# Splitting the first attention weights on ScalarE and VectorE, and multiplying x by V for two batches in two column halves

### Which function is being tuned?

```python
U, _ = jnp.linalg.qr(P)                       # P: 288 x 64
R = expm(A(silu(cond) @ W.T + b))             # A: skew, 64 x 64 for each batch
z = jnp.einsum('btn,nd->btd', x, U)
z_rot = jnp.einsum('btd,bde->bte', z, R)
x = x + jnp.einsum('btd,nd->btn', z_rot - z, U)
# then three layers of attention and MLP; the first one's W_qkv and W_proj
# are the weights that this stage splits into a high and a low f16 part
```

### What does the change do?

The split of the first attention weights leaves GpSimd. ScalarE writes the high parts (a copy with scale 256) after its work in steps 52, 55 and 58; VectorE writes the low parts in six half-width operations inside the loop of the inverse and after it. The product of x and V is taken for two batches together: the even one writes rows 64 to 127 of its PSUM bank and the odd one rows 0 to 63 of the other. For this the first 64 channels of an odd batch's transposed x must lie in the upper half of xz, so four more matmuls with the identity are issued for each odd batch beside its transposes, and the two parts of L change places for odd batches.

```diff
--- before.py
+++ after.py
@@ -125,12 +125,7 @@
     load_rows(sp, v[:, :, 3 * C:4 * C], io[f"proj_w{l}"], T["s_raw"])
 
 
-def split_attention_weights(pool, T, s_hi, n, s_done):
-
-    W, view = T["w_att"], by_chunk(T["staging"])
-    for k in range(2):
-        split(pool, view[:, k, :], W[0][:, 0, k, :], W[0][:, 1, k, :], ALL, s_hi, n + k, s_done)
-    split(pool, view[0:KCH[2], 2, :], W[1][:], W[1][LOW_W, :], LOW_W, s_hi, n + 2, s_done)
+WEIGHTS_STEP = 52
 
 
 SKEW_AT, XT_AT, HORNER_AT, SQUARES_AT = 4, 13, 22, 34
@@ -157,6 +152,8 @@
         at[HORNER_AT + n].append(("horner", n))
     for n in range(NSQ):
         at[SQUARES_AT + n].append(("square", n))
+    for k in range(3):
+        at[WEIGHTS_STEP + 3 * k].append(("weights", k))
     return at
 
 
@@ -252,6 +249,13 @@
         SIDE = side_work()
         HALVES = (slice(0, D0), slice(D0, 2 * D0))
 
+        def weights(k):
+
+            raw, (whole, rest) = by_chunk(T["staging"]), T["w_att"]
+            if k < 2:
+                return raw[:, k, :], whole[:, 0, k, :], whole[:, 1, k, :], ALL
+            return raw[0:KCH[2], 2, :], rest[:], rest[LOW_W, :], LOW_W
+
         def pieces(i):
 
             off, end = i * D0 - i * (i + 1) // 2, (i + 1) * D0 - (i + 1) * (i + 2) // 2
@@ -339,8 +343,6 @@
                         pool.wait_ge(s_tp, 2 * l)
                     pool.tensor_copy(mrep[:, half, :, :], mrow[0:64, half, C - CR:C].unsqueeze(1)
                                      .to_broadcast([64, 3, CR])).then_inc(s_rep, 1)
-            pool.wait_ge(T["s_raw"], T["raw_count"])
-            split_attention_weights(pool, T, s_whi, 0, s_wlo)
 
         @block.scalar
         def _(act):
@@ -355,7 +357,8 @@
                     act.wait_ge(s_xt, n + 1)
                     act.activation(xT[:, c, tokens(b, 0, NTOK)], bank[5 + n % 2][0:KC, :], ACT.Copy).then_inc(s_xT, 1)
                     if c == 0:
-                        act.activation(xz[0:D0, tokens(b, 0, NTOK)], bank[5 + n % 2][0:D0, :], ACT.Copy).then_inc(s_xT, 1)
+                        at, src = HALVES[b % 2], bank[4 if b % 2 else 5 + n % 2]
+                        act.activation(xz[at, tokens(b, 0, NTOK)], src[at, :], ACT.Copy).then_inc(s_xT, 1)
                 elif what[0] == "turn":
                     l, half = what[1:]
                     act.wait_ge(s_tp, 2 * l + half + 1)
@@ -364,6 +367,10 @@
                         for c, rows in ((slice(0, 2), 128), (slice(2, 3), KCH[2])):
                             a = act.activation(mods[0:rows, l, n, c, :], turned[n % 2][0:rows, n, c, :], ACT.Identity, bias=float(n % 2))
                     a.then_inc(s_md, 1)
+                elif what[0] == "weights":
+                    src, hi, lo, of = weights(what[1])
+                    act.wait_ge(T["s_raw"], T["raw_count"])
+                    act.activation(hi, src, ACT.Copy, scale=WS).then_inc(s_whi, 1)
 
             for k in range(D0):
                 if k:
@@ -377,7 +384,8 @@
 
             for b in range(B):
                 act.wait_ge(s_zp, b + 1)
-                act.activation(xz[D0:128, tokens(b, 0, NTOK)], bank[6 + b % 2][D0:128, :], ACT.Copy).then_inc(s_z, 1)
+                at = HALVES[1 - b % 2]
+                act.activation(xz[at, tokens(b, 0, NTOK)], bank[6 + b % 2][at, :], ACT.Copy).then_inc(s_z, 1)
             for b in range(0, B, 2):
                 act.wait_ge(s_fp, b + 1)
                 act.activation(Hf[:, b, :], bank[3 + b % 2][:, 0:C], ACT.Copy).then_inc(s_F[0], 1)
@@ -415,6 +423,10 @@
                         pe.wait_ge(s_xT, n - 1 + (n - 2) // NK + 1)
                     for t in range(NT):
                         mm = pe.transpose(bank[5 + n % 2][0:KC, t * 128:(t + 1) * 128], X[:, b * NT + t, c * KC:(c + 1) * KC], ident[:])
+                    if b % 2 and c == 0:
+                        for t in range(NT):
+                            mm = pe.matmul(bank[4][D0:128, t * 128:(t + 1) * 128], X[:, b * NT + t, 0:D0], ident[:],
+                                           start=True, stop=True)
                     mm.then_inc(s_xt, 1)
                 elif what[0] == "mods":
                     l, r, c = what[1:]
@@ -461,6 +473,8 @@
                 elif what[0] == "horner":
                     n = what[1]
                     pe.wait_ge(s_h, n + 1)
+                    if n == 0:
+                        pe.wait_ge(s_xT, (NK + 1) * B)
                     for b in range(HB):
                         for h in HALVES:
                             mm = pe.matmul(bank[4][h, b * D0:(b + 1) * D0], A[h, 1, b, :], hor[h, n % 2, b, :],
@@ -489,15 +503,17 @@
                 for what in SIDE[k]:
                     side(what)
 
-            def x_times_v(b, cs):
-                if cs[0] == 0:
-                    pe.wait_ge(s_xT, (NK + 1) * (b + 1))
-                    if b >= 2:
-                        pe.wait_ge(s_z, b - 1)
-                for c in cs:
-                    mm = pe.matmul(bank[6 + b % 2][D0:128, :], Vn[:, c, :], xT[:, c, tokens(b, 0, NTOK)], start=(c == 0), stop=(c == NK - 1))
-                if cs[-1] == NK - 1:
-                    mm.then_inc(s_zp, 1)
+            def x_times_v(q, c):
+
+                if c == 0:
+                    pe.wait_ge(s_xT, (NK + 1) * (2 * q + 2))
+                    if q:
+                        pe.wait_ge(s_z, 2)
+                for b in (2 * q, 2 * q + 1):
+                    mm = pe.matmul(bank[6 + b % 2][HALVES[1 - b % 2], :], Vn[:, c, :], xT[:, c, tokens(b, 0, NTOK)],
+                                   start=(c == 0), stop=(c == NK - 1))
+                    if c == NK - 1:
+                        mm.then_inc(s_zp, 1)
 
             pe.wait_ge(s_X, 1)
             pe.transpose(bank[2][0:D0, 0:D0], Xn[:, 0, 0, :], ident[0:D0, 0:D0]).then_inc(s_XT, 1)
@@ -515,27 +531,24 @@
                 if n == 0:
                     pe.wait_ge(s_vn, 1)
                 if n >= 1:
-                    x_times_v((2 * n - 2) // 3, ((2 * n - 2) % 3,))
+                    x_times_v((n - 1) // NK, (n - 1) % NK)
                 pe.wait_ge(s_X, n + 3)
                 pe.wait_ge(s_PT, n + 1)
                 pe.matmul(bank[5][0:D0, 0:D0], Xn[:, (n + 1) % 2, 0, :], PT[:, n % 2, :], start=True, stop=True).then_inc(s_xr, 1)
-                if n >= 1:
-                    x_times_v((2 * n - 1) // 3, ((2 * n - 1) % 3,))
-            x_times_v(2, (2,))
 
             pe.wait_ge(s_Tt, 1)
             pe.matmul(bank[2][0:D0, 0:D0], Tt[:], VT[:, 0:D0], start=True, stop=True)
             pe.matmul(bank[2][0:D0, D0:2 * D0], VT[:, 0:D0], Tt[:], start=True, stop=True).then_inc(s_yp, 1)
-            x_times_v(3, (0,))
+            x_times_v(1, 1)
             pe.wait_ge(s_Y, 1)
             pe.matmul(bank[5][0:D0, 0:C], Y[:, 0, :], VT[:], start=True, stop=True).then_inc(s_up2, 1)
             for b in range(B):
                 mm = pe.matmul(bank[4][0:D0, b * D0:(b + 1) * D0], Rm[:, b, :], Y[:, 1, :], start=True, stop=True)
             mm.then_inc(s_lp, 1)
-            x_times_v(3, (1, 2))
+            x_times_v(1, 2)
 
             pe.wait_ge(s_UT, 1)
-            pe.wait_ge(s_L, 1)
+            pe.wait_ge(s_L, 2)
             for b in range(B):
                 if b >= 2:
                     pe.wait_ge(s_F[b % 2], 1)
@@ -644,6 +657,13 @@
                                                    bank[4][:, i * HB * D0:(i + 1) * HB * D0].rearrange("p (b j) -> p b j", b=HB))
                     last.then_inc(s_R, 1)
 
+            def weights_low(n):
+
+                k, half = n // 2, slice(n % 2 * 2 * C, (n % 2 + 1) * 2 * C)
+                src, hi, lo, of = weights(k)
+                dve.wait_ge(s_whi, k + 1)
+                dve.scalar_tensor_tensor(lo[:, half], src[of, half], WS, hi[of, half], ALU.mult, ALU.subtract).then_inc(s_wlo, 1)
+
             for k in range(D0):
                 step(k)
                 for what in SIDE[k]:
@@ -676,20 +696,25 @@
                 if n == 2:
                     for h, src in enumerate((R[0:D0], R2[:])):
                         for b in range(HB):
-                            dve.tensor_tensor(L[:, HB * h + b, 0, :], src[:, 1, b, :], eyeB[0:D0, b, :], ALU.subtract)
+                            dve.tensor_tensor(L[:, HB * h + b, b % 2, :], src[:, 1, b, :], eyeB[0:D0, b, :], ALU.subtract)
                 dve.wait_ge(s_xr, n + 1)
                 dve.wait_ge(s_PT, n + 1)
                 dve.tensor_tensor(PT[:, (n + 1) % 2, :], bank[5][0:D0, 0:D0], PT[:, n % 2, :], ALU.add).then_inc(s_PT, 1)
+                if n >= 1:
+                    weights_low(n - 1)
             dve.wait_ge(s_PT, 6)
             dve.tensor_scalar(Tt[:], PT[:, 1, :], ccol[:, 0:1], None, ALU.mult).then_inc(s_Tt, 1)
+            weights_low(4)
             dve.wait_ge(s_yp, 1)
             dve.tensor_copy(Y[:], bank[2][0:D0, 0:2 * D0].rearrange("p (i j) -> p i j", i=2)).then_inc(s_Y, 1)
+            weights_low(5)
             dve.wait_ge(s_up2, 1)
```

(5 more changed lines are left out.)

### What does the profiler show before the change?

One profiled execution on the slowest core, in us unless ns is written; L12 is line 12 of the kernel. 1 busy time (PEld: TensorE's weight loads), 2 busy tenths in 40 slices (PEclk: granted clock), 3 DMA queues, 4 the chain that ended last, 5 costly groups with the idle time before them and its releaser, 6 DMA issues. The chain is left out here.

```text
span 1848.8 us, 29248 instructions
## 1 busy us (share of the span) xinstructions
PE 1590.7 (86%) x10136; PEld 787.7 (43%) x10136; DVE 1198.7 (65%) x2920; ACT 1005.6 (54%) x1905; POOL 489.2 (26%) x816
## 2 busy tenths in 40 slices
PE   5797385888988994898988999999999589998898
PEld 1344133233324662233325566666666223332565
DVE  4577635688875746688875765445544668887565
ACT  1311103687785563677784555545556367778463
POOL 2111403435642024344541000000003233564100
PEclk9999996899999996899999999999999789999999
DMA  8300003101101102100102102020000210110000
GB/s 205 84 1 2 1 16 95 32 21 28 40 15 36 36 9 83 35 22 24 40 30 59 36 1 65 1 65 24 13 1 23 68 34 22 26 40 30 1 27 26
DMA packets 44235, 65.43 MB, mean 35 GB/s; under 512 B 13020, under 2 KB 31820, under 8 KB 44090
## 3 DMA queue, kind: packets, MB, share of 16 engines
q1 hardware_dynamic: 39290, 60.69, 12.1%
q0 software_dynamic: 4800, 2.87, 0.6%
HBM read 39.56 MB, written 2.39 MB: 23 GB/s over the span
## 5 line engine op out<-in xcount | busy, mean ns | idle before, releaser
L1354 DVE TENSOR_REDUCE a_minus_max<-a_mx 128x1 f32<-128x512 f32 x768 | 492.3, 684 | 105.7 <-PE a_mx L1267 100.5
L1931 DVE TENSOR_TENSOR m_hidden_parts<-m_hidden,m_hidden_parts 128x512 f16<-128x512 f32 x216 | 148.7, 690 | 294.2 <-ACT m_hidden L1744 294.0
L1157 ACT ACTIVATE a_exp_scores<-a_st 128x512 f32<-128x512 f32 x516 | 275.4, 600 | 104.1 <-PE a_st L1283 101.5
L1744 ACT ACTIVATE m_hidden_parts<-m_hidden,mlp_b 128x512 f16<-128x512 f32 x216 | 148.2, 686 | 196.6 <-PE m_hidden L81 196.5
L1267 PE MATMUL a_mx<-k_stack,q_stack 54*128 54x512 f16 x768 | 161.0, 411 | 87.2 <-DVE a_minus_max L1354 52.1
L1805 PE MATMUL m_out<-m_w_even,m_hidden_parts 128*128 128x288 f16 x1728 | 232.2, 286 | 0.0
L81 PE MATMUL m_hidden<-h_mlp_parts,w_parts 128*128 128x512 f16 x864 | 216.1, 387 | 8.3 <-PEq L879 8.3
L1805 PEld LDWEIGHTS m_out<-m_w_even,m_hidden_parts 128*128 128x128 f16 x1728 | 169.0, 98 | 64.7 <-issue 0.6
L1283 PE MATMUL a_st<-q_stack,k_stack 55*128 55x512 f16 x768 | 148.9, 395 | 26.3 <-ACT h_or_qk L1138 25.5
L1157 ACT ACTIVATE h_mlp_parts<-a_st 128x512 f32<-128x512 f32 x252 | 134.8, 599 | 47.7 <-PE a_st L1283 46.4
L1667 POOL TENSOR_TENSOR m_ln_rstd<-m_ln_var_eps,minus_half 128x4 f32<-128x4 f32 x11 | 12.3, 1121 | 535.5 <-DVE m_ln_var_eps L1853 535.5
(11 more groups left out here) (306 smaller groups left out, 2433.9 us busy)
## 6 DMA issues: line engine op xcount, KB each, us to landing
k_stack<-qk_parts SPq DMA_DIRECT2D x252, 36.0 KB
raw_weights<-in_w SPq DMA_DIRECT2D x6, 1152.0 KB, 5.6
q_stack<-qk_parts SPq DMA_DIRECT2D x108, 54.0 KB
ada_weights<-in_ada_w SPq DMA_DIRECT2D x2, 1944.0 KB, 16.5
raw_weights<-in_w SPq DMA_DIRECT2D x3, 1296.0 KB, 6.1
m_w_raw<-in_w SPq DMA_DIRECT2D x3, 1296.0 KB, 6.4
raw_weights<-in_qkv_w SPq DMA_DIRECT2D x3, 864.0 KB, 5.1
raw_weights<-in_w SPq DMA_DIRECT2D x18, 144.0 KB, 5.9
```

The lines of the kernel that those rows point to most:

```text
L1157: act.activation(e_of(G, hd), st_slots[n % NST][:], ACT.Exp, scale=float(D) ** -0.5 / ROW_ONE).then_inc(s_str, 1)
L1354: dve.tensor_reduce(MX[:, (4 * b + p // 2) % 2, at0:at0 + 1], mx_slots[n % NMX][:], AX_X, ALU.max, negate=True).then_inc(s_mmr, 1)
L1744: a = act.activation(to, hb[f % 3][:], ACT.Gelu_apprx_tanh, bias=b1[:, n, f:f + 1], scale=1.0 / WS)
L1931: dve.tensor_tensor(Hs[:, 1, f % 3, :], g32[:, F % 2, :], Hs[:, 0, f % 3, :], ALU.subtract).then_inc(s_hs, 1)
```

### How long did it take before?

| what | value |
|---|---|
| time, median of 3 runs | 1848.11 us (1846.28 to 1851.59) |
| time of the profiled execution | 1850.5 us, span 1848.8 us |
| TensorE busy | 1590.7 us (86%) |
| VectorE busy | 1198.7 us (65%) |
| ScalarE busy | 1005.6 us (54%) |
| GpSimd busy | 489.2 us (26%) |
| last root of the 64 steps | starts at 213.96 us |
| first instructions of the attention block | 273.87 us |

### What was expected?

Preparation was taken as a serial chain every engine must end before attention, its savings reaching the end nearly one to one. 8.4 + 9 - 4 = 13.4 us less gave 1835 us, 8 times in 10 between 1829 and 1842 us.

### Faster or slower?

Change in run time: -0.7%.

The kernel after takes 1835.44 us (median; 1832.74 to 1836.99) against 1847.93 us before: the ratio is 0.993, with a 95% interval of 0.9914 to 0.9945, so it is faster by 0.55 to 0.86%. The profiled execution took 1835.0 us with a span of 1833.3 us.

What follows compares the result with a forecast made beforehand.

Steps and rivals of the forecast that it cites:

- the pairs: Products of x and V on TensorE after 229 us: overlapping in different columns saves about 11 us, of which 9 us remain.
- The stall beside GpSimd: Between 214.9 and 227.0 us, eight VectorE operations stretched beside GpSimd's weight split; removing this saves about 8.4 us.
- newly exposed: In the tail: VectorE split and factor behind the last inverse step, about 1.6 us, plus 0.4 us waiting for ScalarE.
- The added matmuls: Four two-pass f32 matmuls per odd batch delay steps 14 and 17 by about 2 us each: 4 us cost.
- The low clock: Low clock starts with the attention block, stretching 25 us of TensorE work by up to 20 us; slower overall: 0.03.

### Why was the prediction right?

The kernel got faster by 12.5 us by the medians (1847.93 to 1835.44 us). The main cause is the shorter preparation, whose end moved 13.32 us forward (273.87 to 260.55 us). The forecast was the sum of two gains and one cost, 8.4 + 9 - 4 = 13.4 us, and each has been measured by itself: 8.64 + 9.71 - 4.16 us, less 0.87 us in the last stretch before the attention block, in which TensorE's faster pace came later than before and which the forecast did not have. So the mechanism was right, and the closeness of the sum is in part luck: the pairs gave 0.7 us more than was said, and the last stretch took about as much back.

**The stall beside GpSimd, forecast at 8.4 us, measured 8.64 us.** It was said that VectorE's small operations at the end of the 64 steps stretch to the length of GpSimd's splits of the weights beside them, and that this ends when GpSimd has nothing to do. From the last root to the transposes of V the kernel went from 13.06 us to 4.42 us. With the split alone moved to ScalarE and VectorE this stretch is 4.41 us and the tail behind it unchanged at 31.10 us (the kernel took 1842.24 us); with the split alone put back on GpSimd it is 13.06 us again (1840.0 us). That the low parts on VectorE would cost as much in the tail is excluded by the first of these.

The Trainium skill states the rule, on its page "SBUF — State Buffer", section "Who interferes with whom": "A DVE instruction with two SBUF inputs contends with a GpSimd instruction that reads SBUF"; of the contention on the port pair that the two engines share the section says "it's an exclusive lock". The trace agrees: with the split on GpSimd, the operation on signed_entry and row_dots, both in SBUF, started 0.11 us behind GpSimd's cast, took 1.05 us instead of 0.21 us and ended with the cast, while the operation on twice_positive and alpha, the latter in PSUM, ran its usual 0.14 us in the middle of a GpSimd operation.

**The pairs, forecast at 11 us of which 9 us remain, measured 9.71 us in the tail.** The forecast took the overlap of matmuls in different columns from three f32 products of 32 columns of weights each in the kernel before, which took 1.18 us together. The products of x and V went from 23.1 us to 11.8 us of TensorE's time, 11.3 us, and a pair takes 1.97 us, as long as a single product did. With both products of each pair in the same column half, and nothing else of the order changed, a pair takes 3.67 us, the stretch 9.59 us more, and the kernel 1845.27 us. So the gain is the overlap in the array, and not the smaller count of calls between the small products.

The Trainium skill has this on its page "TensorEngine Tiling (Array Packing)", section "Performance Considerations": weights of 64 columns or fewer allow two column tiles. The trace agrees for f32 products of 512 columns, with 3.67 us for two in the same half against 1.97 us for two in different halves.

Of what was to be newly exposed, 1.6 us behind the last inverse step and 0.4 us for ScalarE, the trace shows waits of TensorE of 1.14 us and 0.55 us, 1.69 us in all and not 2.0 us; 11.3 us less these is 9.6 us, and the tail shows 9.71 us. With the split on GpSimd again, and so no low part ahead of the factor, the wait of 1.14 us is 0.59 us.

**The added matmuls, forecast at 4 us, measured 4.16 us.** The last root came at 218.12 us instead of 213.96 us. With ScalarE's copy moving the rows and these matmuls left out, it came at 214.03 us, and the time was 1831.66 us. The attention block then started 4.94 us earlier than in the changed kernel; 4.09 us of this are the matmuls', and 0.85 us are a shorter last stretch.

**The low clock, the rival that was to cost up to 20 us.** It was said that the shorter, less busy tail might let the slow matmuls begin with the attention block. From the start of that block to the first product for its row maxima the mean granted clock was 0.76 before and 0.72 after, and the stretch took 31.42 us instead of 30.47 us: 0.95 us. These are the two windows, before and then after (length, busy of TensorE, its loads, VectorE, ScalarE, GpSimd, granted clock, DMA share, GB/s):

```profile
273.87:304.34 30.47, 17.59 (x79) 11.45 (x80) 13.98 (x39) 14.65 (x19) 13.09 (x26) 0.76 0.41 115
```

```profile
260.55:291.97 31.42, 18.40 (x79) 11.85 (x80) 13.71 (x39) 14.81 (x20) 13.31 (x26) 0.72 0.44 113
```

TensorE's busy time grew by 0.81 us of it. But the shorter tail is not shown to be the reason. In all six profiled kernels, the one before among them, the record falls to 0.50 within 4 us of the block's start and is at 1.00 again by 18 us behind it: a low clock at the start of the block is nothing new. And this stretch took 31.45 us in the kernel with the tail of before (the split alone moved) and 30.63 us in the one with the shortest preparation of all (the added matmuls left out). So the rival did not come true, and the 0.95 us lie within a spread of 30.47 to 31.45 us whose cause is open.

What stays open: what is behind the start of the attention block took 1574.9 us in the profiled execution before and 1572.8 us after, and 1570.9 to 1583.5 us over all profiled kernels, which are alike there. Nothing was run to explain that spread. The medians of the kernels with single parts miss what was expected of them by up to 3.4 us, and the spread may be why; that is not shown. The marks hold better: from the last root to the transposes of V, and from there to the products for Hf, kernels that are alike there agree within 0.01 us, while the last root itself moves by up to 0.8 us.

### What carries over to other kernels?

Work on an engine that is "off the path" can still sit on it: look in the timeline for tiny operations that took the length of a neighbour's, and move the neighbour's work to an engine or a time where it stretches nothing, as here to ScalarE and to VectorE's idle time behind the steps. When a stage is bound by matmuls with 64 columns of weights, try two of them in different halves: here a pair took 1.97 us, no longer than one. Ask in the same breath what puts the data into the other half: here that took back 4.16 us of the 9.71 us, and a copy that was there anyway did the same at no price.

### What did the runs show of the hardware?

```profile
212.00:262.00 50.00, 36.03 (x84) 12.84 (x84) 19.37 (x53) 3.67 (x8) 14.53 (x10) 1.00 0.00 0
```

```profile
80.00:200.00 120.00, 95.65 (x655) 48.49 (x654) 85.36 (x522) 23.63 (x97) 21.51 (x42) 0.50 0.03 7
...
254.00:258.00 4.00, 4.00 (x19) 3.10 (x18) 3.71 (x9) 0.00 (x0) 0.00 (x0) 1.00 0.00 0
```

(the first fence is before, the second after). Yet a broadcast of 225 columns took 1.01 us in both, and two 512-column products in the same column half took 3.67 us before and 3.67 us again at a recorded 0.50, in the kernel after with both products of a pair in the same half. What did change the pace is seen in the update of x: VectorE took a product every 0.96 us at first and every 0.48 us later. After, the faster pace came at 254.04 us, where the record goes from 0.50 to 1.00; before, it came at 266.39 us, with the record at 1.00 on both sides. VectorE's updates, before and then after:

```profile
265.54 0.45 DVE L698 TENSOR_TENSOR x_tokens<-x_tokens,bank 128x288 f32<-128x288 f32 x1 [0.51 <-PE bank L551]
266.39 6.28 DVE L698 TENSOR_TENSOR x_tokens<-x_tokens,bank 128x288 f32<-128x288 f32 x13 [0.40 <-PE bank L551]
```

```profile
253.27 0.46 DVE L723 TENSOR_TENSOR x_tokens<-x_tokens,bank 128x288 f32<-128x288 f32 x1 [0.51 <-PE bank L564]
254.04 5.30 DVE L723 TENSOR_TENSOR x_tokens<-x_tokens,bank 128x288 f32<-128x288 f32 x11 [0.32 <-PE bank L564]
```

A further gauge is the price of a column. At the slow pace a product of 288 columns every 0.96 us is 3.33 ns a column, at the fast one 1.67 ns; and in the tail before, where the record shows 1.00, the second of two products of 512 columns in a row added 1.70 us (3.67 less 1.97 us), 3.32 ns a column. So the tail probably ran at the lower level in both kernels, and the record of before missed it; this is inferred from the durations, not shown. The lower mean clock of the record after, 0.910 against 0.957, is in any case no loss in the preparation, where the same operations took the same time.

The Trainium skill warns of it on its page "TensorE: Matmul & The Clock Gate", section "Seeing it yourself", which calls the clock events in a profile unreliable on trn2; the traces agree, with the same 3.67 us for two 512-column products at a recorded 1.00 and 0.50.

When this change of pace falls sets the last stretch, from the products for Hf to the attention block: with the change 7.07 us behind the start of those products it took 15.04 us, with 8.27 us 15.75 us, and with 10.11 us 16.62 us. The six kernels are alike there, so this difference of 1.6 us belongs to none of the parts.

ScalarE moved rows 0 to 63 of PSUM to rows 64 to 127 of SBUF at no price: four copies of 512 columns, two of them shifted, took a mean of 583 ns, against 585 ns for the four of the changed kernel, none of them shifted.
